# POOL makes 1/std and the shift and adds part of the bias row; another order in the opening

### What is the reference?

```python
xn = (x - mean(x)) / sqrt(var(x) + 1e-5)
p = xn @ W1 + bias1
M = memory_weights.shape[0] - 1
band = causal_conv(p, memory_weights[1:])
band_sum = sum of the last M rows of p
total = sum of all rows of p
attn = (band + memory_weights[0] * (total - band_sum)) @ W2 + bias2
delta = 0.7 * mean(abs(w))
tern = where(w > delta, 1, where(w < -delta, -1, 0)) * alpha
out = x + attn + (xn @ tern.T + bias)
```

### What does the change do?

POOL computes the exact 1/std and the shift of chunks 1 to 7 in a function `newton`, with seven small operations; VectorE keeps this for chunk 0, and the reciprocal of the root for all. POOL adds the bias row to chunks 0 to 3 during the first phase; VectorE keeps chunks 4 to 7. VectorE makes the low part of W1 and the ternary weights, in two operations in place of POOL's three. POOL clears pieces 7 to 10 of T only once VectorE has normalised its half of chunk 0, and pieces 11 to 15 after the newton of chunk 2. The ternary weight load is issued ahead of the load of chunk 1, and the opening's work on ScalarE, VectorE and TensorE comes in another order. New buffers and semaphores are left out of the diff.

```diff
@@ -62,6 +62,7 @@
     BY_DVE = 2
+    BIAS_BY_POOL = 4
     RUN = LAGS * L
...
@@ -201,8 +208,8 @@
             sp.dma_start(ident[:, :], ident_in).then_inc(ident_loaded, 16)
+            sp.dma_start(w, w_in.rearrange("(h p) d -> p h d", p=P)).then_inc(w_loaded, 16)
             load_x(1)
-            sp.dma_start(w, w_in.rearrange("(h p) d -> p h d", p=P)).then_inc(w_loaded, 16)
             sp.dma_start(mw[0:TAPS + 1, :], mw_in).then_inc(mw_loaded, 16)
@@ -255,17 +262,28 @@

+            def newton(k):
+
+                j = k % 2
+                pool.wait_ge(agg_done, turn(k))
+                nc.gpsimd.tensor_scalar(vareps[j][:, :], meanvar[j][:, :, 1], EPS, None, ALU.add).then_inc(moments_done, 1)
+                nc.gpsimd.tensor_scalar(negmean[j][:, :], meanvar[j][:, :, 0], -1.0, None, ALU.mult).then_inc(moments_done, 1)
+                pool.wait_ge(rinv_done, turn(k))
+                nc.gpsimd.tensor_tensor(square[j][:, :], rinv[j][:, :], rinv[j][:, :], ALU.mult).then_inc(square_done, 1)
+                pool.wait_ge(moments_done, 2 * k)
+                pool.wait_ge(square_done, k)
+                nc.gpsimd.tensor_tensor(newt[j][:, :], vareps[j][:, :], square[j][:, :], ALU.mult).then_inc(product_done, 1)
+                pool.wait_ge(product_done, k)
+                nc.gpsimd.tensor_scalar(newt2[j][:, :], newt[j][:, :], -0.5, 1.5, ALU.mult, ALU.add).then_inc(factor_done, 1)
+                pool.wait_ge(factor_done, k)
+                nc.gpsimd.tensor_tensor(rstd[j][:, :], newt2[j][:, :], rinv[j][:, :], ALU.mult).then_inc(rstd_by_pool, 1)
+                pool.wait_ge(rstd_by_pool, k)
+                nc.gpsimd.tensor_tensor(shift[j][:, :], negmean[j][:, :], rstd[j][:, :], ALU.mult).then_inc(shift_by_pool, 1)
+
             clear_T(range(0, 7))
-            pool.wait_ge(W1h_done, 1)
-            nc.gpsimd.tensor_tensor(W1l[:, :, :], W1[:, :, :], W1h[:, :, :].bitcast(f32),
-                                    ALU.subtract).then_inc(W1l_done, 1)
+            pool.wait_ge(xn_first[1], 2)
             clear_T(range(7, 11))
-
-            pool.wait_ge(delta_done, 2)
-            nc.gpsimd.tensor_scalar(wneg, w, delta[:, 1:2], None, ALU.is_lt).then_inc(wneg_done, 1)
-            nc.gpsimd.tensor_scalar(tern, w, delta[:, 0:1], None, ALU.is_gt).then_inc(wneg_done, 1)
-            pool.wait_ge(wneg_done, 2)
-            nc.gpsimd.tensor_tensor(tern, tern, wneg, ALU.subtract).then_inc(tern_done, 1)
+            newton(1)

@@ -280,16 +298,30 @@

+            def add_biases(k):
+
+                for u in range(2):
+                    pool.wait_ge(ffn_added[u], k + 1)
+                    at = x[:, chunk_tiles(k, 2 * u, 2), :]
+                    nc.gpsimd.tensor_tensor(at, at, biasrow[:, :].unsqueeze(1).to_broadcast([P, 2, D]),
+                                            ALU.add).then_inc(early_biases, 1)
+
             def y_low(h, k):
...

+            newton(2)
+            pool.wait_ge(biasrow_done, 1)
             clear_T(range(11, G // GS))
...
                     add_ffn(k, u)
+                if k + 3 < CHUNKS:
+                    newton(k + 3)
+                if 1 <= k <= BIAS_BY_POOL:
+                    add_biases(k - 1)
             for h, k in HALVES:
@@ -307,14 +339,17 @@

-                act.wait_ge(shift_done, turn(k) if k else 1)
+                if k:
+                    act.wait_ge(shift_by_pool, k)
+                else:
+                    act.wait_ge(shift_done, 1)
                 if k >= 2:
...
             def normalise(k, j):
-                act.wait_ge(shift_done, turn(k))
+                act.wait_ge(shift_by_pool, k)
                 act.wait_ge(xT_mm[KH - 1], k - 1)
@@ -349,6 +384,10 @@
             root(turn(1), 1)
+            act.wait_ge(wT_mm, 1)
+            nc.scalar.activation(wT[:, :, :], y_ps[1][:, :].rearrange("p (h o) -> p h o", h=KH),
+                                 ACT.Copy).then_inc(wT_done, 1)
+            normalise_first(1, 1)

@@ -358,15 +397,12 @@
                                  ACT.Copy, scale=-1.0).then_inc(pads_done, 1)
-            normalise_first(1, 1)
+            act.wait_ge(small_loaded, 16 * 3)
+            take_ffn(0, [0])
             x_high(1)
+            take_ffn(0, [1])
             root(turn(2), 0)
-            act.wait_ge(wT_mm, 1)
-            nc.scalar.activation(wT[:, :, :], y_ps[1][:, :].rearrange("p (h o) -> p h o", h=KH),
-                                 ACT.Copy).then_inc(wT_done, 1)
             normalise_first(2, 0)
-            act.wait_ge(small_loaded, 16 * 3)
-            take_ffn(0)

@@ -475,9 +511,9 @@

-            def x_low(k):
-
-                for h in range(KH):
+            def x_low(k, halves=range(KH)):
+
+                for h in halves:
                     dve.wait_ge(hi_done[h], k + 1)
@@ -490,7 +526,10 @@

-                dve.wait_ge(shift_done, turn(k))
+                if k:
+                    dve.wait_ge(shift_by_pool, k)
+                else:
+                    dve.wait_ge(shift_done, 2)
                 if k >= 2:
@@ -516,26 +555,27 @@
             normalise_rest(0, 0)
-
-            def invert_fully(k, j):
-                invert(turn(k), j)
-                newton_a(turn(k), j)
-                newton_b(turn(k), j)
-                newton_c(turn(k), j)
-                shifts(turn(k), j)
-
-            statistics(1, 1)
-            x_low(0)
-            invert_fully(1, 1)
+            dve.wait_ge(W1h_done, 1)
+            V.tensor_tensor(W1l[:, :, :], W1[:, :, :], W1h[:, :, :].bitcast(f32), ALU.subtract).then_inc(W1l_done, 1)
+
+            dve.wait_ge(x_loaded[1], 16)
+            tile_statistics(1, 1, range(2))
+            x_low(0, [0])
+            tile_statistics(1, 1, range(2, CH))
+            x_low(0, [1])
+            aggregate(1, 1, range(CH))
+            dve.wait_ge(delta_done, 2)
+            V.tensor_scalar(wneg, w, delta[:, 1:2], None, ALU.is_lt).then_inc(wneg_done, 1)
+            dve.wait_ge(wneg_done, 1)
+            V.scalar_tensor_tensor(tern, w, delta[:, 0:1], wneg, ALU.is_gt, ALU.subtract).then_inc(tern_done, 1)
+            invert(turn(1), 1)
+            to_filter_layout(0, 0)
             normalise_rest(1, 1)
-            to_filter_layout(0, 0)
             to_filter_layout(0, 1)
-            dve.wait_ge(x_loaded[2], 16)
-            tile_statistics(2, 0, range(2))
-            x_low(1)
-            tile_statistics(2, 0, range(2, CH))
-            aggregate(2, 0, range(CH))
-            invert_fully(2, 0)
+            statistics(2, 0)
+            x_low(1, [0])
+            invert(turn(2), 0)
+            x_low(1, [1])
             normalise_rest(2, 0)
@@ -545,11 +585,6 @@
                 to_filter_layout(k, 1)
-                if more >= 2:
-                    newton_a(turn(k + 2), j)
-                    newton_b(turn(k + 2), j)
-                    newton_c(turn(k + 2), j)
-                    shifts(turn(k + 2), j)
                 if more >= 1:
@@ -601,14 +636,16 @@
                 dve.wait_ge(o_mm[u], CHUNKS + k + 1)
-                dve.wait_ge(biases_added, 2 * k + u + 1)
+                if k >= BIAS_BY_POOL:
+                    dve.wait_ge(biases_added, 2 * (k - BIAS_BY_POOL) + u + 1)
                 at = x[:, chunk_tiles(k, 2 * u, 2), :]
...
             dve.wait_ge(biasrow_done, 1)
-            for k in range(CHUNKS):
+            for k in range(BIAS_BY_POOL, CHUNKS):
                 add_biases(k)
+            dve.wait_ge(early_biases, 2 * BIAS_BY_POOL)
             dve.wait_ge(y_done, SETS)
@@ -631,7 +668,7 @@
                 dve.wait_ge(o_mm[1], 2 * CHUNKS + t)
-                dve.wait_ge(biases_added, 2 * CHUNKS)
+                dve.wait_ge(biases_added, 2 * (CHUNKS - BIAS_BY_POOL))
                 at = x[:, TILES - 2 + t, :]
@@ -692,7 +729,7 @@

-                for t in (0, 2, 1, 3):
+                for t in range(CH):
                     pe.wait_ge(xn_first[t // 2], 2 * k + t % 2 + 1)
@@ -706,6 +743,15 @@

+            pe.wait_ge(W1h_done, 1)
+            pe.wait_ge(W1l_done, 1)
+
+            project(0)
+            pe.wait_ge(tern_done, 1)
+            for d in range(KH):
+                for o in range(KH):
+                    last = nc.tensor.transpose(y_ps[1][:, d * D + o * P:d * D + (o + 1) * P], tern[:, o, d * P:(d + 1) * P], ident[:, :])
+            last.then_inc(wT_mm, 1)
             pe.wait_ge(mw_loaded, 16 * 3)
@@ -713,21 +759,11 @@
             last.then_inc(taps_mm, 1)
-            pe.wait_ge(W1l_done, 1)
-            pe.wait_ge(W1h_done, 1)
-
-            project(0)
+            pe.wait_ge(wT_done, 1)
+            feed_forward(0, [0])
             first_transposes(1, 1)
-            project_high(1)
-
-            pe.wait_ge(tern_done, 1)
-            for d in range(KH):
-                for o in range(KH):
-                    last = nc.tensor.transpose(y_ps[1][:, d * D + o * P:d * D + (o + 1) * P], tern[:, o, d * P:(d + 1) * P], ident[:, :])
-            last.then_inc(wT_mm, 1)
-            project_low(1)
```

(12 more changed lines are left out.)

### Where does the old version spend its time?

How to read it: one execution, slowest core, us unless ns; L and a number is a source line. 1 busy time by engine, 2 the same in 40 slices (tenths; PEclk the granted TensorE clock), 3 DMA queues, 4 the chain that set the end, 5 groups by cost and what they waited for, 6 DMA issues and landing times.

```text
span 113.7 us, 3234 instructions
## 1 busy us (share of the span) xinstructions
PE 104.9 (92%) x1304; PEld 94.5 (83%) x1304; DVE 91.3 (80%) x207; ACT 66.1 (58%) x140; POOL 56.5 (50%) x59
## 2 busy tenths in 40 slices
PE   6960999799999999999999999999999999999990
PEld 6940977579878797969698999999998999999980
DVE  0749973979999999999783341999999999997961
ACT  5162560449595959595982252244499699998000
POOL 8959199905344352617097404000046719999300
PEclk9999656999999999999999999999999999999999
DMA  2899700599499979800000000000000001666795
GB/s 85 248 357 175 197 5 12 135 355 324 69 152 153 164 94 136 133 6 0 0 0 0 6 0 6 6 6 0 6 6 6 3 0 49 215 213 219 265 334 186
DMA packets 29053, 12.30 MB, mean 108 GB/s; under 512 B 19270, under 2 KB 29040, under 8 KB 29040
## 3 DMA queue, kind: packets, MB, share of 16 engines
q1 hardware_dynamic: 29040, 12.11, 44.6%
HBM read 7.78 MB, written 4.33 MB: 106 GB/s over the span
## 4 chain that ended last, share of the span: by engine, by line
PE 87%; DMA 4%; DVE 4%; ACT 1%; SPq 1%; issue 0%
PE y_ps L753 10%; PE xT_ps L753 10%; PE pT_ps L666 8%; PE pT_ps L658 8%; PE pT_ps L659 7%; PE o_ps L682 7%; PE o_ps L683 7%; PE xT_ps L648 5%; DMA W<-in_L_attn_W_dram 4%; PE pT_ps L766 2%; PE xT_ps L700 2%; DVE xn L497 2%; PE pT_ps L774 2%; PE pT_ps L768 2%; PE xT_ps L766 2%; PE o_ps L766 2%
## 5 line engine op out<-in xcount | busy, mean ns | idle before, releaser
L280 POOL TENSOR_TENSOR x<-x,ffn 128x512 f32<-128x512 f32 x16 | 20.3, 1295 | 26.7 <-ACT ffn L334 26.7
L286 POOL TENSOR_TENSOR lo<-p,hi 128x512 fp32r<-128x512 f32 x14 | 18.0, 1300 | 18.4 <-ACT hi L410 18.4
L488 DVE STREAM_TRANSPOSE p<-pT_ps 128x512 f32<-128x512 f32 x16 | 16.6, 1110 | 5.2 <-PE pT_ps L666 5.2
L305 ACT ACTIVATE xn<-x,shift,rstd 128x256 f32<-128x256 f32 x26 | 13.7, 591 | 7.8 <-DVE shift L475 7.8
L584 DVE STREAM_TRANSPOSE p<-T 128x512 f32<-128x512 f32 x16 | 16.9, 1089 | 0.0
L682 PE MATMUL o_ps<-wT,hi 128*128 128x256 f32 x64 | 16.2, 291 | 0.0
L683 PE MATMUL o_ps<-wT,lo 128*128 128x256 f32 x64 | 15.5, 281 | 0.0
L658 PE MATMUL pT_ps<-hi,W1h 128*128 128x512 f32 x32 | 13.8, 433 | 0.7 <-ACT hi L327 0.7
L440 DVE BATCH_NORM_STATS2 stats<-x 128x6 f32<-128x256 f32 x32 | 11.3, 411 | 3.5 <-DMA x<-n_L_attn_input_data_dram 3.5
L659 PE MATMUL pT_ps<-hi,W1l 128*128 128x512 f32 x32 | 13.6, 425 | 0.0
L327 ACT ACTIVATE hi<-xT_ps 128x512 fp32r<-128x512 f32 x16 | 9.3, 588 | 6.2 <-PE xT_ps L700 6.2
(11 more groups left out here) (97 smaller groups left out, 215.2 us busy)
## 6 DMA issues: line engine op xcount, KB each, us to landing
out_dram<-x SPq DMA_DIRECT2D x15, 256.0 KB, 2.2
x<-n_L_attn_input_data_dram SPq DMA_DIRECT2D x7, 512.0 KB, 6.3
T<-padded_taps SPq DMA_DIRECT2D x8, 256.0 KB
x<-n_L_attn_input_data_dram SPq DMA_DIRECT2D x2, 256.0 KB, 2.8
W<-in_L_attn_W_dram SPq DMA_DIRECT2D x2, 256.0 KB, 4.8
ffn<-in_L_ffn_weight_dram SPq DMA_DIRECT2D x1, 256.0 KB, 5.8
out_dram<-x SPq DMA_DIRECT2D x2, 128.0 KB, 2.0
T<-padded_taps SPq DMA_DIRECT2D x4, 56.0 KB
```

The costliest lines, as they stand in the source:

```text
L280: nc.gpsimd.tensor_tensor(at, at, ffn[u][:, :].rearrange("p (t c) -> p t c", t=2), ALU.add).then_inc(ffn_added[u], 1)
L286: nc.gpsimd.tensor_tensor(ylo[h][k % PAIRS][:, :], yT[h][:, k * N:(k + 1) * N], yhi[h][k % PAIRS][:, :].bitcast(f32), ALU.subtract).then_i ...
L305: return nc.scalar.activation(xn[j][:, t, :], x[:, k * CH + t, :], ACT.Identity, bias=shift[j][:, t:t + 1], scale=rstd[j][:, t:t + 1])
L488: V.transpose(dst.rearrange("p r b n -> p (b n) r"), pT_ps[h][:, :].rearrange("p (n i) -> p n i", i=L)[:, :, ::-1]).then_inc(p_done[h], 1)
```

### How fast was the old version?

| | |
|---|---|
| time, median of 3 runs | 116.28 us (115.55 to 116.89) |
| time of the profiled execution | 115.59 us |
| its span | 113.7 us |
| TensorE busy | 104.9 us, 92% |
| VectorE busy | 91.3 us, 80% |
| ScalarE busy | 66.1 us, 58% |
| POOL busy | 56.5 us, 50% |
| mean granted TensorE clock, 12 to 21 us | 0.62 |
| mean granted TensorE clock, other windows asked for | 1.00 |

### Did it help?

Change in run time: +3.0%.

The change made the kernel slower: 119.23 us median of 4 runs (118.63 to 121.03) against 115.91 us median of 4 runs (114.89 to 116.89), a ratio of 1.0299 with a 95% interval of 1.0187 to 1.0411. The profiled execution took 119.12 us, with a span of 117.2 us against 113.7. All ratios here leave out the executions in which the granted clock was lower and the time longer, so they differ a little from the quotient of the medians.

The account below looks back on a forecast made before the run. The prediction took the first phase to turn in a ring over ScalarE, POOL and VectorE, 5.94 us a turn. From 116.3 us, minus 1 (opening) plus 3.4 (ring) gave 118.7 us, range 115.0 to 121.5.

Parts of the forecast that it names:

- The ring loses 3.4 us: First phase, chunks 3 to 7: seven POOL operations (1.3 us) plus handovers (1.5) against 0.65 cost 4 x 0.85 = 3.4 us.
- The first projection could start up to 4 us earlier, and 1 us of that is kept: Opening: memsets held back, W1 split off POOL; five memsets, 3.5 us together, then hold up POOL's first additions.
- The early bias additions fit into POOL's turn: First phase on POOL: bias additions of 2.56 us just fit, 2.56 + 1.5 + 2.56 = 6.6 of 6.8 us a turn.
- The bias additions taken from VectorE lie where TensorE does not wait for them: Bias additions moved off VectorE: TensorE doesn't wait for them there; the sum has no term for this.
- It ends faster if POOL's small operations cost some 0.1 us: First phase: the ring then holds 5.94 us, the opening's gain comes through, time 113.5 us; chance of faster 0.23.

### Why was the prediction right?

The main cause of the loss is the place of the newton of chunks 3 to 7: seven small POOL operations behind POOL's two additions, in a ring through ScalarE (normalise, take the feed-forward result), POOL (add it, make the next shift) and back. (Newton stands for the small operations that make 1/std exact, with the shift.) In the changed kernel one turn of that ring took 7.27 us in place of 5.94, and its four turns put chunk 7's normalisation from 53.95 to 58.79 us. In the changed kernel with the bias row back on VectorE the time was 119.62 us; with that newton on VectorE too it was 112.65 us. And the old kernel with only that newton on POOL took 121.28 us beside 115.39 us. The seven operations had their inputs 1.64 us before the additions ended; no run put them between the two additions, so how much of the loss is the queue and how much the length of the chain was not separated.

- *The ring loses 3.4 us, as the next shift comes from seven POOL operations behind the additions.* Right in mechanism, too small in size. The prediction took 1.5 us from the additions' end to the next normalisation and so a turn of 6.8 us; it was 1.99 us. It had 0.19 us for an operation, and the rows have 0.19 to 0.23; but in the chain of seven, most of which wait for the one before, they take 1.88 us from the first start to the last end (42.35 to 44.23). The four turns cost 5.35 us.
- *The first projection could start up to 4 us earlier, and 1 us of that is kept.* The start moved by 4.09 us, from 14.24 to 10.15. (Before, VectorE's two normalisations ended at 11.79, 0.47 us after the memsets; the prediction has them end a little ahead of these.) Chunk 3 is 0.51 us earlier, and 0.42 us of that was there at chunk 0's first normalisation already (6.93 in place of 7.35), as it was in the old kernel with only the newton on POOL (6.92); by this count the change kept some 0.1 us. The prediction's reason was that the clearing of five pieces of T holds up POOL's first additions. The clearing was the cause, but not by that way: it held VectorE's normalisation of chunk 2, which took 4.76 us in place of 0.74, and when the additions had ended, POOL's newton of chunk 3 still waited 0.69 us for VectorE's statistics. With the clearing put behind chunk 3's newton, chunk 3 came 2.34 us earlier.
- *The early bias additions fit into POOL's turn.* Right: POOL kept 0.31 us idle in a turn, and without them the turn was the same 7.27 us. What the prediction did not see is that they shut out the other place for the newton: with the newton on VectorE and the bias additions still on POOL the turn was 8.0 us, and the time 121.79 us beside 116.18 us.
- *The bias additions taken from VectorE lie where TensorE does not wait for them.* That step failed, by up to 1 us. From the first matmul with W2 to the end of the span the kernel before took 26.5 us and the changed one 25.6 us. With VectorE adding all eight chunks' bias rows this stretch took 25.9 to 26.5 us in all five profiles, with POOL adding four it took 25.4 to 25.6 us in all three. VectorE's additions there took 9.72 us and then 4.91 us, and only in the second case did VectorE idle behind them. In four of the five profiles TensorE then waits for VectorE's last sums, for 0.28 to 0.64 us, and in none of the three. In the kernel before, the fifth, no such wait is listed, so its part of the difference is not explained by it.
- *It ends faster if POOL's small operations cost some 0.1 us.* They cost 0.2 us, so this way did not come about. The 113.5 us that the prediction gave for it is not worked out there; its own sum without the ring's loss is 115.3 us.

The sum was 116.3 - 1 + 3.4 = 118.7 us. By the profiles it was -0.5 up to chunk 3, +5.35 from the ring and -1.4 from the later phases, 3.5 us in all. The terms of the ring and of the later phases were off by 2 and 1.4 us in opposite directions, so it is partly luck that the sum came so close to the measured 119.23 us. Of the 1.4 us, some 0.95 lie behind the first matmul with W2. The other 0.44 lie in the filter phase, which takes 24.0 to 24.8 us in the eight profiles with no pattern by the place of the work, so they show nothing.

### What carries over to other kernels?

Look for the ring that a phase turns in, not only for the busiest engine: here TensorE was full at 5.94 us a turn, and the ring over ScalarE, POOL and VectorE was just as long, so every tenth added to it showed. Work moved to an engine with spare time is queued behind what this engine does already; if that is the ring's own work, the spare time is of no use, and a chain of small dependent operations adds its whole length to each turn (here 1.88 us for operations that are busy for 0.2 us each). And a move that frees one engine can shut out the place from which another step was moved: try the parts of a change one by one.

### What did the runs show of the hardware?

VectorE's operations with two inputs in SBUF, the on-chip memory, were held by POOL's additions, one for each POOL operation. Steps on 128x4 elements took 1.20 and 1.21 us in place of 0.16 while POOL added bias rows, whereas the reciprocal and the transposes beside POOL's additions kept their 0.17 and 1.1 us. The Trainium skill, "SBUF — State Buffer", section "Who interferes with whom", states that a VectorE instruction with two inputs in SBUF contends with a GpSimd instruction that reads SBUF, because its second input comes through a read interface that the two share; the 1.2 us agree with that.

VectorE's normalisation of 128x256 elements (0.74 us for two tiles) was held by POOL's memsets too: two tiles took 4.76 us beside five memsets and one addition. The same section names `tensor_scalar` among the operations that can enter a mode in which they contend with GpSimd; this trace agrees. How long such a hold lasts was not the same in every run: in the changed kernel with the bias row back on VectorE, the same two tiles beside the same memsets took 2.95 us, and the memsets 3.74 us in place of 3.45.

On 128x4 elements a POOL operation was busy for 0.19 to 0.23 us and a VectorE one for 0.16. In chains in which each waits for the one before, POOL's started 0.27 to 0.34 us apart and VectorE's some 0.20 us.
